# Second layer's attention: the last two diagonal key tiles of a group taken as one step

## The chip, the cores and the metric

The kernel runs on one core of one Trainium2 chip. The metric is the device time of one execution in microseconds; the time before is the median of three runs. The engines are PE (TensorE, matmuls), ACT (ScalarE), DVE (VectorE), POOL (GpSimd) and SP (SyncE, which issues DMAs). They run side by side and wait for each other only through semaphores; each takes its own instructions in the order in which they are written.

## The reference

The program is a stack of four layers, each an attention-like part and a feed-forward part, each added to the residual `x`. The change is in the attention of the second layer (called L1 in the code), on one sequence of T = 2048 tokens of width D = 128:

```python
B, T, _ = x.shape
qkv = x @ w_qkv
q, k, v = jnp.split(qkv, [H * HD, H * HD + G * HD], axis=-1)      # H = 16 heads, G = 4 key heads, HD = 8
q, k = _rope(_l2_qk_norm(q)), _rope(_l2_qk_norm(k))
k = jnp.repeat(k, HPG, axis=2); v = jnp.repeat(v, HPG, axis=2)    # HPG = 4 query heads share a key head
scores = jnp.einsum('bhqd,bhkd->bhqk', q, k) / sqrt(HD)
scores = where(causal, scores, -1e30)
out = jnp.einsum('bhqk,bhkd->bhqd', softmax(scores), v)
return out.reshape(B, T, H * HD) @ w_o
```

Since q and k have unit length, the scores are small and the kernel takes no maximum out of the softmax: it exponentiates the scores, sets the masked ones to zero, and divides by the sum at the end.

## The kernel before

`l1_attention` calls `l1_qkv` (projection, norm, rotation, splitting of q and k into bf16 parts) and then `l1_core`, which holds everything the change touches.

The constants are P = 128 (a key tile, and the partitions), BANK = 512 (a block of queries, and the float32 columns of one PSUM bank), TPB = 4 key tiles per block and NB = 4 blocks. A *group* is one block b of 512 queries and one index h of the four query heads that share a key head; the four key heads g are worked on together, on four sets of 32 partitions. So there are 16 groups, in the order (b, h). Group (b, h) needs the key tiles t = 0 to 4(b+1) - 1. Each tile was one *step*: 4, 8, 12 or 16 steps per group, 160 in all, the list `pairs`. The last four tiles of a group lie on the diagonal. There only the queries from the tile's first key on matter, so `width(b, t)` is 512, 384, 256, 128 for them, and the first 128 of these columns must be masked.

The work of a step m, by engine:

- **qk(m)**, PE, L1397: 12 matmuls (three bf16 parts by four key heads) into the score ring `psS`, which has three slots of two banks. A step uses two slots, 2m and 2m+1 modulo 3, each with two key heads. PE waits first until the first exponential of step m-1 is done.
- **exp**, ACT, L1457: two ACTIVATEs per step, one per slot, from PSUM to the ring `prob` of six slots in SBUF. A shape 128x1024 in the profile is two key heads of 512 columns; 128x768, 128x512 and 128x256 are the widths 384, 256 and 128. An ACTIVATE also waits until the pv of three steps before is done.
- **mask**, POOL, L1471: on diagonal steps only, two products per step with the 0/1 triangle `causal_k`, on the first 128 columns of each key head (128x256).
- **pv(m)**, PE, L1413: 8 matmuls in the trace (four in the code, each in float32 and shown as two) that add V times the probabilities into `psO`. V has a column of ones, so that the softmax sums come out with it. PE waits for the masks or for the exponentials of the step, and at tile 0 of a group until DVE has copied the group before out of `psO`.

PE's order is written out by hand: at position s it issues qk(s), then pv(s - 2) (`LAG = 2`). At position last + 3, with last the last step of a group, it also issues `sums` (L1425), which spreads the softmax sums over partitions; at positions last + 6 to last + 9 after the fourth group of a block it issues the output projections (L1433), one each.

DVE ends each group: it copies `psO` to `zs` (L1485), takes the reciprocal of the sums (L1489), multiplies (L1491), and only then may copy the next group's `psO`. After each block it adds the projected rows to X (L1478).

The change doesn't touch ring sizes, `LAG`, the sums, the projections or DVE's part. It touches what a step is (`pairs`), and with it qk, pv, exp and mask.

Of the kernel before, what the change touches and what calls it, by code (L numbers as in the profile page):

```python
# [18 lines left out]
ALU = mybir.AluOpType  # L19
# [3 lines left out]
P = 128  # L23
# [3 lines left out]
BANK = 512  # L27
NB = T // BANK
TPB = BANK // P
# [4 lines left out]
def bcast(ap, shape):  # L34

    return ap.broadcast_to(shape)
# [1318 lines left out]
def l1_core(nc, sp, QS, KS, V, W, X, K, H, G, HD):  # L1355

    HPG = H // G
    Q = P // G
    RING = 6
    prob = sp.sb("prob", [P, RING, 2 * BANK])  # L1360
# [5 lines left out]
    psS = sp.ps("scores", [P, 3, 2 * BANK])  # L1366
    psO = sp.ps("outs", [P, BANK])
    psD = sp.ps("sums_and_y", [P, BANK])

    groups = [(b, h) for b in range(NB) for h in range(HPG)]  # L1370
    pairs = [(b, h, t) for b, h in groups for t in range(TPB * (b + 1))]
    last_of = {(b, h): m for m, (b, h, t) in enumerate(pairs)}
    diagonal = [t >= TPB * b for b, h, t in pairs]
    masks_to = [2 * sum(diagonal[:m + 1]) for m in range(len(pairs))]
    LAG = 2
    names = "wo_loaded spread_set qk_done exp_done mask_done pv_done z_copied den_ready rden_ready z_done y_ready y_added".split()
    S = {n: sp.sem(n) for n in names}

    def width(b, t):
        return min(BANK, (b + 1) * BANK - t * P)  # L1380

    with nc.Block() as block:
        @block.sync
        def _(sync):
            sync.dma_start(wo[:, :, :], W["l1_w_o"]).then_inc(S["wo_loaded"], 16)

        @block.tensor
        def _(pe):
            def qk(m):
                b, h, t = pairs[m]  # L1390
                w = width(b, t)
                if m >= 1:
                    pe.wait_ge(S["exp_done"], 2 * m - 1)
                for r in range(3):
                    for g in range(G):
                        rows = slice(g * Q, (g + 1) * Q)
                        last = nc.tensor.matmul(psS[:, (2 * m + g // 2) % 3, g % 2 * BANK:g % 2 * BANK + w], KS[rows, r, t * P:(t + 1) * P],  # L1397
                                                QS[rows, h, (b + 1) * BANK - w:(b + 1) * BANK], start=(r == 0), stop=(r == 2))
                        if r == 2 and g % 2 == 1:
                            last.then_inc(S["qk_done"], 1)  # L1400

            def pv(m):
                b, h, t = pairs[m]
                w = width(b, t)
                if t == 0 and m > 0:
                    pe.wait_ge(S["z_copied"], groups.index((b, h)))
                if diagonal[m]:
                    pe.wait_ge(S["mask_done"], masks_to[m])
                else:
                    pe.wait_ge(S["exp_done"], 2 * m + 2)  # L1410
                for g in range(G):
                    n = 2 * m + g // 2
                    last = nc.tensor.matmul(psO[g * Q:(g + 1) * Q, BANK - w:BANK], V[:, t, g, :], prob[:, n % RING, g % 2 * BANK:g % 2 * BANK + w],  # L1413
                                            start=(t == 0), stop=(t == TPB * b + TPB - 1), skip_group_check=True)
                last.then_inc(S["pv_done"], 1)

            def sums(k):
                if k == 0:
                    pe.wait_ge(S["spread_set"], 2)
                elif k % HPG == 0:  # L1420
                    pe.wait_ge(S["y_added"], k // HPG)
                else:
                    pe.wait_ge(S["rden_ready"], k)
                pe.wait_ge(S["z_copied"], k + 1)
                nc.tensor.matmul(psD[:, :], spread[:, :, :].rearrange("p h d -> p (h d)"), zs[:, :], start=True, stop=True).then_inc(S["den_ready"], 1)  # L1425

            def project(b, j):
                if j == 0:
                    if b == 0:
                        pe.wait_ge(S["wo_loaded"], 16)  # L1430
                    pe.wait_ge(S["z_done"], HPG * (b + 1))
                for h in range(HPG):
                    last = nc.tensor.matmul(psD[:, j * D:(j + 1) * D], ZT[:, b % 2, h, j * P:(j + 1) * P], wo[:, h, :], start=(h == 0), stop=(h == HPG - 1))  # L1433
                last.then_inc(S["y_ready"], 1)

            after = {last_of[bg] + LAG + 1: k for k, bg in enumerate(groups)}
            for s in range(len(pairs) + 2 * LAG + 4 + TPB):
                if s < len(pairs):
                    qk(s)
                if 0 <= s - LAG < len(pairs):  # L1440
                    pv(s - LAG)
                if s in after:
                    sums(after[s])
                for j in range(TPB):
                    if s - 3 - j in after and after[s - 3 - j] % HPG == HPG - 1:
                        project(after[s - 3 - j] // HPG, j)

        @block.scalar
        def _(act):
            for n in range(2 * len(pairs)):  # L1450
                b, h, t = pairs[n // 2]
                w = width(b, t)
                act.wait_ge(S["qk_done"], n + 1)
                if n >= RING:
                    act.wait_ge(S["pv_done"], (n - RING) // 2 + 1)
                two = "p (j c) -> p j c"
                nc.scalar.activation(prob[:, n % RING, :].rearrange(two, j=2)[:, :, 0:w], psS[:, n % 3, :].rearrange(two, j=2)[:, :, 0:w], ACT.Exp,  # L1457
                                     scale=HD ** -0.5).then_inc(S["exp_done"], 1)

        @block.gpsimd  # L1460
        def _(pool):
            nc.gpsimd.memset(spread[:, :, :], 0.0).then_inc(S["spread_set"], 1)
            pool.wait_ge(S["spread_set"], 1)

            nc.gpsimd.affine_select(out=spread[:, :, :], in_=spread[:, :, :], compare_op=ALU.not_equal, fill=1.0, base=-HD,
                                    pattern=[[-Q, G], [0, Q]], channel_multiplier=1).then_inc(S["spread_set"], 1)
            for n in range(2 * len(pairs)):
                if diagonal[n // 2]:
                    pool.wait_ge(S["exp_done"], n + 1)
                    v = prob[:, n % RING, :].rearrange("p (j c) -> p j c", j=2)[:, :, 0:P]  # L1470
                    nc.gpsimd.tensor_tensor(v, v, bcast(K.causal_k[:, :].unsqueeze(1), [P, 2, P]), ALU.mult).then_inc(S["mask_done"], 1)  # L1471

        @block.vector
        def _(dve):
# [1928 lines left out]
```

## Time and profile before

| | |
|---|---|
| Median of 3 runs | 3739.62 us (3737.28 to 3740.67) |
| Profiled execution | 3737.84 us, its span 3735.5 us |
| Mean granted PE clock | 0.935 |
| Busy share over the span | PE 85%, DVE 64%, POOL 50%, ACT 47% |
| ACT, L1457 (exp) | 320 ACTIVATEs, 266.3 us busy, mean 894 ns |
| POOL, L1471 (mask) | 128, 91.1 us busy, mean 738 ns |
| PE, L1413 (pv) | 1280 matmuls, 151.0 us busy |
| `l1_core` | from 1650.2 to 1975.1 us of the span |

How to read the rows below. A row of the busy view gives a stretch and its length, then for PE, PE's weight loads, DVE, ACT and POOL the busy microseconds and the number of instructions, then the granted PE clock, the share of DMA and its rate. A row of the timeline gives the start, the time from the first start to the last end of x alike instructions in a row, engine, line, operation, output and inputs, shape, number, and in brackets the idle time ahead of it on its engine with the instruction that ended it. A row of the groups gives the same names, the count, then the busy time in us and the mean duration of one in ns, then the idle time before and what ended it. Matmul ends are modelled, and a matmul still drains while the next one is issued, so starts are surer than ends.

### The profile page before, as it was taken

To read this page: it belongs to the slowest core of one execution; us is meant where nothing else is said; L and a number is where in the kernel's file an instruction comes from. 1 tells how busy PE (TensorE), PEld (TensorE's weight loads), DVE (VectorE), ACT (ScalarE), POOL (GpSimd) and SP (SyncE) were. 2 spreads that over 40 slices of the span, in tenths; PEclk is the share of its full clock that TensorE was granted. 3 is DMA by queue.
4 is the path that set the end of the run, shared out by engine and by line. 5 is a ranking of instruction groups with operands and counts; after the bars stand their busy time and mean duration, and the time that the engine had idled before them with its cause. 6 is when DMAs were issued, how large, how long until landed. Compare 5 with 4: busy or idle time off the path is not lost. (4 is left out here: it accounts for less than half of the span.)

```text
span 3735.5 us, 52239 instructions
## 1 busy us (share of the span) xinstructions
PE 3164.6 (85%) x19641; PEld 1725.9 (46%) x19641; DVE 2382.3 (64%) x3808; ACT 1741.6 (47%) x2873; POOL 1884.6 (50%) x1355
## 2 busy tenths in 40 slices
PE   5999999999977798949997998677678777897998
PEld 3333333333323498922223333455447456445665
DVE  6876877777624698852114444999876676687112
ACT  2223333333335476748892223767366465233332
POOL 3567777777782587743122443555553442355000
PEclk9999999999998899979998999788799999897899
DMA  1000000000000000000001001000000100000000
GB/s 44 1 1 1 1 1 1 1 1 1 1 1 26 1 1 2 1 5 2 1 2 54 0 0 40 10 1 1 3 1 7 36 1 8 31 6 10 37 0 11
DMA packets 23511, 33.26 MB, mean 9 GB/s; under 512 B 9530, under 2 KB 19492, under 8 KB 22308
## 3 DMA queue, kind: packets, MB, share of 16 engines
q1 hardware_dynamic: 23268, 30.02, 2.5%
q8 instruction: 153, 2.51, 0.3%
q14 instruction: 90, 0.74, 0.1%
HBM read 28.24 MB, written 1.05 MB: 8 GB/s over the span
## 5 line engine op out<-in xcount | busy, mean ns | idle before, releaser
L576 POOL TENSOR_TENSOR prob_sum<-prob_sum,prob 128x1024 f32<-128x1024 f32 (+3 forms) x264 | 527.6, 1998 | 138.4 <-ACT prob L503 116.6
L503 ACT ACTIVATE prob<-ring 128x1024 f32<-128x1024 f32 (+1 forms) x320 | 287.0, 897 | 650.8 <-PE ring L400 650.8
L669 DVE TENSOR_REDUCE bank_max<-ring 128x2 f32<-128x1024 f32 (+2 forms) x320 | 334.6, 1057 | 58.4 <-PE ring L461 52.5
L416 PE MATMUL outs<-prob,v 128*64 128x512 f32 (+3 forms) x1280 | 304.7, 554 | 20.3 <-POOL prob L606 20.3
L397 PE MATMUL ring<-q,k 64*128 64x512 f32 (+3 forms) x1280 | 313.6, 567 | 7.7 <-issue 3.9
L1457 ACT ACTIVATE prob<-scores 128x1024 f32<-128x1024 f32 (+3 forms) x320 | 266.3, 894 | 42.7 <-PE scores L1397 42.5
L1024 POOL TENSOR_TENSOR all_sums<-sim_tile 128x1024 f32<-128x1024 f32 x128 | 248.0, 1968 | 60.6 <-DVE picked L1108 36.2
L1142 PE MATMUL weights<-diag_rz,picked 128*128 128x128 f32 x2048 | 243.2, 280 | 38.6 <-ACT diag_rz L1052 23.3
L1142 PEld LDWEIGHTS weights<-diag_rz,picked 128*128 128x128 f32 x2048 | 237.3, 195 | 43.4 <-ACT diag_rz L1052 23.8
L1848 POOL TENSOR_TENSOR hidden<-hidden,weight_rows 128x512 f32<-128x512 f32 x108 | 135.5, 1269 | 175.1 <-DVE hidden L1876 89.2
L1471 POOL TENSOR_TENSOR prob<-prob,causal_k 128x256 f32<-128x256 f32 x128 | 91.1, 738 | 220.2 <-ACT prob L1457 220.0
L2093 PE MATMUL y<-wo_gated,prods 128*128 128x128 f32 x512 | 108.2, 349 | 100.6 <-DVE prods L2198 100.6
L1046 ACT ACTIVATE all_exps<-all_sums,neg_best 128x512 f32<-128x512 f32 x256 | 170.5, 681 | 28.0 <-DVE picked L1108 22.6
L397 PEld LDWEIGHTS ring<-q,k 64*128 64x128 f32 x1280 | 101.7, 185 | 168.4 <-issue 114.5
L1108 DVE SCALAR_TENSOR_TENSOR picked<-all_sums,best,all_exps 128x512 f32<-128x512 f32 x256 | 176.6, 735 | 3.2 <-PE weights L1142 2.1
L1872 DVE TENSOR_TENSOR silu<-sigmoid,gate 128x512 f32<-128x512 f32 (+1 forms) x108 | 74.1, 686 | 153.5 <-ACT sigmoid L1811 153.5
L1660 DVE SCALAR_TENSOR_TENSOR X<-y,expert_weights,X 128x128 f32<-128x128 f32 x128 | 36.0, 344 | 207.6 <-PE y L1627 207.6
L1811 ACT ACTIVATE sigmoid<-gate 128x512 f32<-128x512 f32 (+1 forms) x108 | 64.3, 596 | 221.6 <-PE up L1752 221.6
L2439 POOL TENSOR_TENSOR prob<-prob,rden 128x1536 f32<-128x1536 f32 x32 | 88.1, 2752 | 155.2 <-DVE rden L2563 155.2
L1650 ACT ACTIVATE hidden<-gate,b 128x512 f32<-128x512 f32 x128 | 88.0, 687 | 151.8 <-PE gate L1617 151.6
L1413 PE MATMUL outs<-prob,v_and_ones 128*32 128x512 f32 (+3 forms) x1280 | 151.0, 544 | 1.2 <-POOL prob L1471 1.1
L2093 PEld LDWEIGHTS y<-wo_gated,prods 128*128 128x128 f32 x512 | 93.5, 257 | 125.3 <-DVE prods L2198 119.7
(509 smaller groups left out, 7446.0 us busy)
## 6 DMA issues: line engine op xcount, KB each, us to landing
rope_tables<-const_xpos SPq DMA_DIRECT2D x2, 2048.0 KB, 7.2
w_all<-in_L_ffn_W SPq DMA_DIRECT2D x2, 2048.0 KB, 11.3
taps_of_channel<-in_l_taps SPq DMA_DIRECT2D x1, 2048.0 KB, 7.5
w_all<-in_L_ffn_Wd SPq DMA_DIRECT2D x1, 1728.0 KB, 15.9
w_all<-in_L_ffn_Wg SPq DMA_DIRECT2D x1, 1584.0 KB, 6.9
w_all<-in_L_ffn_Wu SPq DMA_DIRECT2D x1, 1584.0 KB, 10.8
wqkv<-in_L_ffn_wqkv SPq DMA_DIRECT2D x2, 768.0 KB, 8.8
X<-in_L_attn_resid_pre SPq DMA_DIRECT2D x1, 1024.0 KB, 4.9
```

Of the source, the lines that this page charges most:

```text
L397: nc.tensor.matmul(ps[:, h * BANK:h * BANK + w], k32[r, p % 2, k * P:(k + 1) * P], q32[r, p % 2, cols], start=True, stop=False)
L416: last = nc.tensor.matmul(psZ[r, BANK - w:BANK], V[:, p % 2, k, r], prob[:, n % PROBS, h * BANK:h * BANK + w], start=(k == 0), stop=(k == ...
L503: nc.scalar.activation(prob[:, n % PROBS, :].rearrange(two, h=2)[:, :, 0:w], ring(("qk", n)).rearrange(two, h=2)[:, :, 0:w], ACT.Exp).then ...
L576: nc.gpsimd.tensor_tensor(total[:, :, BANK - w:BANK], before[:, :, BANK - w:BANK], prob[:, n % PROBS, :].rearrange(two, h=2)[:, :, 0:w], A ...
L669: nc.vector.tensor_reduce(bmax[:, :, t, j], both[:, :, 0:w], axis=AX_X, op=ALU.max).then_inc(S["dve_used"], 1)
L1024: nc.gpsimd.tensor_tensor(sums[:, n % RING, :].rearrange("p (i j) -> p i j", j=NK), bcast(simt[:, u % 2, h, :].unsqueeze(2), [P, NK, NK]), ...
L1046: nc.scalar.activation(psE[:, m % RING, :], sums[:, n % RING, i * BANK:(i + 1) * BANK], ACT.Exp, bias=nmax[:, u % 2, h:h + 1]).then_inc(S[ ...
L1108: nc.vector.scalar_tensor_tensor(out=picked[:, n % RING, half], in0=sums[:, n % RING, half], scalar=best[:, u % 2, h, TOP - 1:TOP], in1=ps ...
L1142: last = nc.tensor.matmul(psW[:, u % 2, e // TPB, (e % TPB) * P:(e % TPB + 1) * P], picked[:, n % RING, e * P:(e + 1) * P], diag[:, n % RI ...
L1413: last = nc.tensor.matmul(psO[g * Q:(g + 1) * Q, BANK - w:BANK], V[:, t, g, :], prob[:, n % RING, g % 2 * BANK:g % 2 * BANK + w], start=(t ...
L1457: nc.scalar.activation(prob[:, n % RING, :].rearrange(two, j=2)[:, :, 0:w], psS[:, n % 3, :].rearrange(two, j=2)[:, :, 0:w], ACT.Exp, scal ...
L2093: last = nc.tensor.matmul(psY[:, b, j * D:(j + 1) * D], prod[:, i, t * P:(t + 1) * P], wog[i // 2][:, u, :], start=(u == 0 and j == 0 and ...
```

## The change

`key_steps(b)` now lists the steps of a group, each a list of parts (tile, column offset). All tiles but the last two are steps of one part at offset 0. The last two, of widths 256 and 128, are one step with two parts: columns 0 to 255 and 256 to 383 of each key head's bank. Such a step has 24 qk matmuls ahead of its first exponential's release (in the order part, then r, then g), two exponentials of 384 columns per key head (128x768), two masks that act on two runs of 128 columns per key head, and the pv matmuls of both tiles. Groups have 3, 7, 11 or 15 steps, 144 in all. Semaphore counts, positions of `sums` and `project`, ring slots and `LAG` follow the new list by the same formulas.

```diff
--- before.py
+++ after.py
@@ -1367,10 +1367,15 @@
     psO = sp.ps("outs", [P, BANK])
     psD = sp.ps("sums_and_y", [P, BANK])
 
+    def key_steps(b):
+
+        end = TPB * (b + 1)
+        return [[(t, 0)] for t in range(end - 2)] + [[(end - 2, 0), (end - 1, 2 * P)]]
+
     groups = [(b, h) for b in range(NB) for h in range(HPG)]
-    pairs = [(b, h, t) for b, h in groups for t in range(TPB * (b + 1))]
-    last_of = {(b, h): m for m, (b, h, t) in enumerate(pairs)}
-    diagonal = [t >= TPB * b for b, h, t in pairs]
+    pairs = [(b, h, parts) for b, h in groups for parts in key_steps(b)]
+    last_of = {(b, h): m for m, (b, h, parts) in enumerate(pairs)}
+    diagonal = [parts[0][0] >= TPB * b for b, h, parts in pairs]
     masks_to = [2 * sum(diagonal[:m + 1]) for m in range(len(pairs))]
     LAG = 2
     names = "wo_loaded spread_set qk_done exp_done mask_done pv_done z_copied den_ready rden_ready z_done y_ready y_added".split()
@@ -1379,6 +1384,9 @@
     def width(b, t):
         return min(BANK, (b + 1) * BANK - t * P)
 
+    def step_width(b, parts):
+        return parts[-1][1] + width(b, parts[-1][0])
+
     with nc.Block() as block:
         @block.sync
         def _(sync):
@@ -1387,31 +1395,35 @@
         @block.tensor
         def _(pe):
             def qk(m):
-                b, h, t = pairs[m]
-                w = width(b, t)
+                b, h, parts = pairs[m]
                 if m >= 1:
                     pe.wait_ge(S["exp_done"], 2 * m - 1)
-                for r in range(3):
-                    for g in range(G):
-                        rows = slice(g * Q, (g + 1) * Q)
-                        last = nc.tensor.matmul(psS[:, (2 * m + g // 2) % 3, g % 2 * BANK:g % 2 * BANK + w], KS[rows, r, t * P:(t + 1) * P],
-                                                QS[rows, h, (b + 1) * BANK - w:(b + 1) * BANK], start=(r == 0), stop=(r == 2))
-                        if r == 2 and g % 2 == 1:
-                            last.then_inc(S["qk_done"], 1)
+                for t, off in parts:
+                    w = width(b, t)
+                    for r in range(3):
+                        for g in range(G):
+                            rows = slice(g * Q, (g + 1) * Q)
+                            at = g % 2 * BANK + off
+                            last = nc.tensor.matmul(psS[:, (2 * m + g // 2) % 3, at:at + w], KS[rows, r, t * P:(t + 1) * P],
+                                                    QS[rows, h, (b + 1) * BANK - w:(b + 1) * BANK], start=(r == 0), stop=(r == 2))
+                            if (t, off) == parts[-1] and r == 2 and g % 2 == 1:
+                                last.then_inc(S["qk_done"], 1)
 
             def pv(m):
-                b, h, t = pairs[m]
-                w = width(b, t)
-                if t == 0 and m > 0:
+                b, h, parts = pairs[m]
+                if parts[0][0] == 0 and m > 0:
                     pe.wait_ge(S["z_copied"], groups.index((b, h)))
                 if diagonal[m]:
                     pe.wait_ge(S["mask_done"], masks_to[m])
                 else:
                     pe.wait_ge(S["exp_done"], 2 * m + 2)
-                for g in range(G):
-                    n = 2 * m + g // 2
-                    last = nc.tensor.matmul(psO[g * Q:(g + 1) * Q, BANK - w:BANK], V[:, t, g, :], prob[:, n % RING, g % 2 * BANK:g % 2 * BANK + w],
-                                            start=(t == 0), stop=(t == TPB * b + TPB - 1), skip_group_check=True)
+                for t, off in parts:
+                    w = width(b, t)
+                    for g in range(G):
+                        n = 2 * m + g // 2
+                        at = g % 2 * BANK + off
+                        last = nc.tensor.matmul(psO[g * Q:(g + 1) * Q, BANK - w:BANK], V[:, t, g, :], prob[:, n % RING, at:at + w],
+                                                start=(t == 0), stop=(t == TPB * b + TPB - 1), skip_group_check=True)
                 last.then_inc(S["pv_done"], 1)
 
             def sums(k):
@@ -1448,8 +1460,8 @@
         @block.scalar
         def _(act):
             for n in range(2 * len(pairs)):
-                b, h, t = pairs[n // 2]
-                w = width(b, t)
+                b, h, parts = pairs[n // 2]
+                w = step_width(b, parts)
                 act.wait_ge(S["qk_done"], n + 1)
                 if n >= RING:
                     act.wait_ge(S["pv_done"], (n - RING) // 2 + 1)
@@ -1467,8 +1479,9 @@
             for n in range(2 * len(pairs)):
                 if diagonal[n // 2]:
                     pool.wait_ge(S["exp_done"], n + 1)
-                    v = prob[:, n % RING, :].rearrange("p (j c) -> p j c", j=2)[:, :, 0:P]
-                    nc.gpsimd.tensor_tensor(v, v, bcast(K.causal_k[:, :].unsqueeze(1), [P, 2, P]), ALU.mult).then_inc(S["mask_done"], 1)
+                    d = len(pairs[n // 2][2])
+                    v = prob[:, n % RING, :].rearrange("p (j u c) -> p j u c", j=2, c=2 * P)[:, :, 0:d, 0:P]
+                    nc.gpsimd.tensor_tensor(v, v, bcast(K.causal_k[:, :].unsqueeze(1).unsqueeze(1), [P, 2, d, P]), ALU.mult).then_inc(S["mask_done"], 1)
 
         @block.vector
         def _(dve):
```

## Rows read from the trace of the kernel before

**Rows 1.** Busy time in the stretch of `l1_core`, with neighbours left out

```profile
1650.20:1975.10 324.90, 289.19 (x3360) 81.81 (x3360) 78.56 (x52) 267.58 (x321) 91.58 (x130) 0.98 0.01 2
```

**Rows 2.** Timeline, ACT, then all engines, at a late group's end

```profile
1925.17 4.33 ACT L1457 ACTIVATE prob<-scores 128x1024 f32<-128x1024 f32 x6
...
1927.19 4.89 POOL L1471 TENSOR_TENSOR prob<-prob,causal_k 128x256 f32<-128x256 f32 x7 [0.19 <-ACT prob L1457]
...
1927.87 0.51 PE L1397 MATMUL scores<-q_partsT,k_partsT 32*128 32x256 bf16 x12
...
1928.31 1.06 PE L1413 MATMUL outs<-prob,v_and_ones 128*32 128x512 f32 x8
...
1929.31 0.35 PE L1397 MATMUL scores<-q_partsT,k_partsT 32*128 32x128 bf16 x12
...
1929.58 0.85 PE L1413 MATMUL outs<-prob,v_and_ones 128*32 128x384 f32 x8
...
1930.37 0.83 PE L1397 MATMUL scores<-q_partsT,k_partsT 32*128 32x512 bf16 x12
...
1931.12 0.64 PE L1413 MATMUL outs<-prob,v_and_ones 128*32 128x256 f32 x8
1931.23 3.88 ACT L1457 ACTIVATE prob<-scores 128x1024 f32<-128x1024 f32 x4 [0.88 <-PE scores L1397]
...
1932.31 0.83 PE L1397 MATMUL scores<-q_partsT,k_partsT 32*128 32x512 bf16 x12 [0.55 <-ACT prob L1457]
...
1933.07 0.43 PE L1413 MATMUL outs<-prob,v_and_ones 128*32 128x128 f32 x8
1933.56 0.69 DVE L1485 COPY z_sums<-outs 128x512 f32<-128x512 f32 x1 [22.52 <-PE outs L1413]
...
1934.25 0.83 PE L1397 MATMUL scores<-q_partsT,k_partsT 32*128 32x512 bf16 x12 [0.76 <-ACT prob L1457]
```

**Rows 3.** Groups of instructions by shape: ACT's smaller exponentials, POOL's products

```profile
L1457 ACT ACTIVATE prob<-scores 128x1024 f32<-128x1024 f32 x224 | 217.1, 1021 | 31.9 <-PE scores L1397 31.7
...
L1471 POOL TENSOR_TENSOR prob<-prob,causal_k 128x256 f32<-128x256 f32 x128 | 91.1, 738 | 220.2 <-ACT prob L1457 220.0
...
L1457 ACT ACTIVATE prob<-scores 128x768 f32<-128x768 f32 x32 | 24.3, 822 | 1.1 <-PE scores L1397 1.1
...
L1457 ACT ACTIVATE prob<-scores 128x512 f32<-128x512 f32 x32 | 17.4, 595 | 1.2 <-PE scores L1397 1.2
...
L1457 ACT ACTIVATE prob<-scores 128x256 f32<-128x256 f32 x32 | 10.5, 381 | 8.6 <-PE scores L1397 8.6
...
L576 POOL TENSOR_TENSOR prob_sum<-prob_sum,prob 128x1024 f32<-128x1024 f32 x168 | 401.5, 2390 | 125.6 <-ACT prob L503 116.6 <-POOL prob_sum L576 0.9
...
L1848 POOL TENSOR_TENSOR hidden<-hidden,weight_rows 128x512 f32<-128x512 f32 x108 | 135.5, 1269 | 175.1 <-DVE hidden L1876 89.2 <-ACT weight_rows L1830 85.9
```

**Rows 4.** Timeline behind the last projection of the first block

```profile
1702.58 0.61 PE L1397 MATMUL scores<-q_partsT,k_partsT 32*128 32x512 bf16 x8 [0.76 <-ACT prob L1457]
```

**Rows 5.** Timeline of the short groups: the loop over DVE, and its exit

```profile
1676.43 0.69 DVE L1485 COPY z_sums<-outs 128x512 f32<-128x512 f32 x1
...
1677.17 1.07 PE L1413 MATMUL outs<-prob,v_and_ones 128*32 128x512 f32 x8
...
1679.23 0.34 PE L1397 MATMUL scores<-q_partsT,k_partsT 32*128 32x128 bf16 x12
1679.34 3.36 DVE L1489 RECIPROCAL rden<-sums_and_y 128x512 f32<-128x512 f32 x1 [2.21 <-PE sums_and_y L1425]
...
1680.29 0.83 PE L1397 MATMUL scores<-q_partsT,k_partsT 32*128 32x512 bf16 x12
...
1683.55 0.69 DVE L1485 COPY z_sums<-outs 128x512 f32<-128x512 f32 x1
...
1684.93 1.07 PE L1413 MATMUL outs<-prob,v_and_ones 128*32 128x512 f32 x8
```

**Rows 6.** Timeline of the last group's end: its last pv

```profile
1962.34 0.42 PE L1413 MATMUL outs<-prob,v_and_ones 128*32 128x128 f32 x8 [0.73 <-POOL prob L1471]
```

## The prediction

> **What bounds the kernel now.** The program runs its layers one after another, so only the stretch of `l1_core` matters, 1650.2 to 1975.1 us of a span of 3735.5 us. I read four views: the busy times of that stretch, its groups of instructions by shape, and two timelines, one across the end of a late group, one across the short groups at the start.
>
> The first says that PE is busy 289 of 324.9 us and ACT 268, at a granted clock of 0.98: neither is idle for long, and neither alone explains the length [rows 1]. The timeline does. In the middle of a group a step costs 1.94 us (1932.31 to 1934.25), which is ACT's two exponentials; PE issues qk in 0.76 us and pv in 1.00 us (1928.31 to 1929.31) and waits out the rest, about 0.18 us [rows 2]. At the end of a group this turns: the exponentials shrink with the tile, but PE, which takes its work in the written order qk(s), pv(s-2), must still get through the wide pv of two steps before. From qk(14) at 1927.87 it issues without a pause: 0.44 for qk(14), 1.00 for pv(12), 0.27 for qk(15), 0.79 for pv(13), so qk of the next group's tile 0 (call it qk(0')) goes out at 1930.37. ACT, done with tile 15, idles 0.88 us before 1931.23 [rows 2]. So **at each group's end PE's queue ahead of qk(0') sets the time**. Then come 1.18 us of room beside ACT behind each of qk(0') and qk(1'), in which pv(14) and pv(15) issue in only 0.57 and 0.36 (their busy 0.64 and 0.43 less the 0.07 by which pv(12)'s busy time of 1.07 is longer than its 1.00) [rows 2].
>
> **What the change does to that order.** Matmuls keep their number and widths. Tiles 14 and 15 become one step c: qk(c) is 24 matmuls, pv(c) 16. Steps fall from 160 to 144, ACTIVATEs from 320 to 288 (32 of 512 and 32 of 256 columns become 32 of 768), masks from 128 to 96. One step fewer between tile 13 and the next group means that pv(13) no longer stands ahead of qk(0') but behind it.
>
> Retold on the same group [rows 2, 3]:
> - qk(c) goes out at 1927.87 and takes 0.44 + 0.27 = 0.71, so pv(12) starts at 1928.58 and PE is free at 29.58 (+1.00).
> - The first exponential of c needs the last but two of the 24 matmuls. qk(0') takes 0.76 to issue and its exponential follows 0.86 after its start, so 0.10 lies between; hence 27.87 + 0.71 + 0.10 = 28.68. ACT was free at 28.41 (29.50 less 0.54 and 0.54 for the two 128x512 ones), so it waits 0.27. It ends at 28.68 + 0.82 = 29.50.
> - qk(0') waits for that: qk(1') goes out 0.06 after its exponential ends (31.23 + 1.02 = 32.25), so 29.56. PE's 29.58 is the later. **qk(0') moves from 1930.37 to 1929.58: 0.79 us.**
> - Does the gain hold? First exponential of 0' at 30.44, qk(1') at 31.52. Between, pv(13) needs 0.79 of 1.18. Then pv(c) at 32.28 needs 0.57 + 0.36 = 0.93 of 1.18; qk(2') follows at 33.46, against 34.25: still 0.79.
>
> The 0.79 is thus PE work put where PE was idle.
>
> **The mask** is what pv(c) waits for. POOL is done with tile 13 at 1927.19 + 3 x 0.70 = 29.29 [rows 2], before the first exponential of c ends, and starts about 29.58. No row shows this operation (two runs of 128 columns in each of two halves, 512 columns in all). From below a 256-column mask of today, 0.73; from above the 1024-column product of L576, 2.39. The nearest row is L1848, a product 512 wide, 1.27 [rows 3], and I take that. Two masks end at 32.12, 0.16 before pv(c) wants them; up to 1.32 each they cost nothing. DVE's copy of the outputs (0.69, 0.06 after pv ends, as at 1933.56) would end at 34.03; pv(0') wants it at 34.22. Cover 0.15 to 0.2 us both times, thin.
>
> At no cost besides: ring and PSUM slots. Each step still takes two of three score buffers and two of six probability buffers. No DMA is touched. The stall where the sums matmuls stand in PE's queue comes at the same distance from the group's end, and stays.
>
> **The sum over the stage**, with k the group, 0 to 15.
> - k = 5 to 14, ten ends like the above: 7.9.
> - k = 4 has the projections of the first block in PE's queue. Each stands between two steps, so that PE is behind ACT there and masks and exponentials are early; only after the last of them does PE wait once, 0.76 before qk at 1702.58 [rows 4]. With c the same matmuls stand in a queue one step shorter and run on without that wait: 0.76, and 0.79 at most.
> - k = 0 to 3, the short groups. Their period is 7.12 us between copies (1676.43 to 1683.55), and it is a loop that has no exponential in it: copy 0.69, pv(0') from 1677.17 and the sums behind it until 1679.34, reciprocal 3.36, product, copy again [rows 5]. c cannot shorten that. What stays is the start-up ahead of the loop, at a lower clock: between 0 and one group's 0.79; I take 0.5. At its exit qk of the next block goes out at the place of qk(15), 1.06 earlier, but pv(0') then waits for the copy that ends at 1684.24, so it starts at 84.29 and not 84.93: 0.64.
> - k = 15, the tail. Nothing follows to fill PE, so the end is masks, then pv. Today pv(15) starts at 1962.34 when the last mask is done and takes 0.42 [rows 6]. Then the masks end at 1959.79 + 2.54 = 62.33 (everything 30.21 later than in the group above: 1932.08, where POOL's seven masks end [rows 2], plus 30.21 is 62.29, and pv(15) starts 0.05 later), pv(c) starts at 62.38 and takes 1.00: a loss of 0.62. With the mask at 0.73 this is a gain of 0.45, at 2.39 a loss of 2.9.
>
> Gain 7.9 + 0.76 + 0.5 + 0.64 - 0.62 = **9.2 us**. The profiled execution took 3737.84 us (span 3735.5, and 2.3 around it), so 3728.6; the median of the runs is 1.8 above it, 3739.62, so **3730.4 us**.
>
> **A rule against it.** ACT is busy 268 of 325 us and its handoff decides when PE goes on [rows 1, 2]. The Trainium skill ("Perfetto Trace Analysis", Optimizing Scalar/DVE Operations) says that grouping pays where the engine is saturated (it gives about 93 ns per ScalarE instruction on SBUF), and that where it isn't but makes bubbles elsewhere, work is done sooner in smaller pieces. Estimated from that page, grouping gives 32 x 93 ns = 3.0 us and no more, and the coarser handoff speaks against any; by that the time would be about 3736.6. The rows show both halves, and the coarser handoff only as 0.27 us of ACT's waiting.
>
> **Rivals.**
> 1. *Only ACT's fixed cost comes back.* By busy time the two old shapes take 17.4 + 10.5 us, and 32 more of the third would take 24.3: 3.6 [rows 3], less 0.6 of tail: 3.0, so 3736.6. It is what the rule above would bring about. This holds if qk(0') is not released earlier, say because the 24 matmuls come later than their parts add up to. For it: the two conditions of qk(0') lie within 0.02 us, so any delay of either counts in full. Against: 0.8 us of delay in 1.7 is much.
> 2. *The mask gives nothing*: 1.46 each, two of today's. Then pv(c) is 0.28 late, the copy ends at 34.31 and pv(0') is 0.14 late. Each end yields 0.65, the tail loses 1.0: 7.15 + 1.14 - 1.0 = 7.3, so 3732.3.
> 3. *Slower: the broken-up pattern makes the mask a bound.* At 2.39 pv(c) starts at 34.42, qk(2') at 35.35, pv(0') 2.0 late: 1.21 lost at each of 11 ends, 2.9 in the tail, 1.1 gained: +15.0, so 3754.6. It decides from 1.76 us per mask on (below, the 0.79 outweighs it). For it: the cover is thin and no row shows the pattern. Against: today's mask already reads its second operand broadcast over two separate runs, at 0.73 for 256 columns.
>
> **How the numbers follow.** Forecast 0.66, rival 1 0.15, rival 2 0.13, rival 3 0.06. What a measurement of this kernel can tell from no change is about 0.2%, 7.5 us: below 3732.1 is faster. The forecast lies 1.7 us inside; I give 0.60 of its 0.66 to faster, half of rival 2, nothing of rival 1: 0.66. Slower 0.06, the rest 0.28. Range: below, 3727, from the sum with start-up 0.79 and a short mask, 10.5 us, and 1.7 for the spread of three runs (3.4 wide); above, 3736.8, which takes in rivals 1 and 2 and leaves out 3.
>
> **What would show it.** Of after: 768-column exponentials 64 in number at 0.82; the mask of 512 columns near 1.27; the idle time of ACT before the next group's first exponential down from 0.88 to about 0.33, with 0.27 before c's; pv(13) behind qk(0'); the distance of two late groups' copies 0.79 shorter; that of the short groups unchanged near 7.1. Wrong would be: a mask over 1.32, pv(0') waiting for the copy, or a period that shrank by much less than 0.79.

## The result, and the profile after

The changed kernel takes 3726.03 us, the median of six runs (3723.8 to 3730.07), against 3737.99 us for six runs of the kernel before (3731.78 to 3740.67). The ratio is 0.9969, with a 95% interval of 0.9959 to 0.9979, so it is faster by 0.2 to 0.4%. Timed a second time (five and nine runs), the ratio was 0.9963, 0.9949 to 0.9977. The forecast was 3730.4, a gain of 9.2 us, with a range of 3727.0 to 3736.8: the direction and the mechanism came true, the time lies 1.0 us below the range, so the range was missed.

The profiled execution took 3726.11 us, its span 3724.3. The stage of `l1_core`, from the first qk to the last add to X, took 324.67 us before and 314.65 after: 10.0 us shorter. Its busy row, with columns as in [rows 1]:

```profile
1649.00:1963.80 314.80, 286.32 (x3360) 85.25 (x3360) 78.42 (x52) 265.31 (x289) 87.79 (x98) 0.97 0.01 2
```

PE, ACT and POOL have 2 to 4 us less work each; the stage lost 10. Of PE's share 2.9 us is busy time and 7.2 us is idle time, so it was mostly waiting that went. The shapes, where the rows before were those of [rows 3]:

```profile
L1469 ACT ACTIVATE prob<-scores 128x1024 f32<-128x1024 f32 x224 | 217.1, 1021 | 29.7 <-PE scores L1407 29.6
...
L1469 ACT ACTIVATE prob<-scores 128x768 f32<-128x768 f32 x64 | 48.5, 815 | 3.6 <-PE scores L1407 2.7
L1484 POOL TENSOR_TENSOR prob<-prob,causal_k 128x256 f32<-128x256 f32 x64 | 47.4, 754 | 209.1 <-ACT prob L1469 208.9
L1484 POOL TENSOR_TENSOR prob<-prob,causal_k 128x512 f32<-128x512 f32 x32 | 40.0, 1271 | 3.5 <-ACT prob L1469 2.0
```

The 512-column mask, which no row before showed, takes 1.27 us. ACT's total idle time ahead of the 128x1024 shape hardly changed (31.9 to 29.7 us), which hides two movements. At tile 0 of the groups in blocks 2 and 3 it fell from 7.1 to 1.9 us. In the short groups it rose from 2.8 to 5.0, as the wait that stood ahead of the old 128x256 shape now stands ahead of tile 0. The waits behind the sums matmul (0.87 us in each group from k = 4 on) and behind the projections stay.

The timeline across a late group's end, to be read against [rows 2] (subtract 11.7 us from the starts there to lay the two on each other at the first row of qk). A row that merges several instructions carries the shape of the first: the five POOL masks are three of 256 columns and then the two of 512, and the 24 matmuls of qk(c) are twelve of 256 columns and twelve of 128.

```profile
1915.48 4.78 POOL L1484 TENSOR_TENSOR prob<-prob,causal_k 128x256 f32<-128x256 f32 x5 [0.19 <-ACT prob L1469]
...
1916.16 0.67 PE L1407 MATMUL scores<-q_partsT,k_partsT 32*128 32x256 bf16 x24
...
1916.77 1.06 PE L1425 MATMUL outs<-prob,v_and_ones 128*32 128x512 f32 x8
...
1917.77 0.83 PE L1407 MATMUL scores<-q_partsT,k_partsT 32*128 32x512 bf16 x12
...
1918.52 0.85 PE L1425 MATMUL outs<-prob,v_and_ones 128*32 128x384 f32 x8
1918.63 5.82 ACT L1469 ACTIVATE prob<-scores 128x1024 f32<-128x1024 f32 x6 [0.24 <-PE scores L1407]
...
1919.71 0.83 PE L1407 MATMUL scores<-q_partsT,k_partsT 32*128 32x512 bf16 x12 [0.33 <-ACT prob L1469]
...
1920.46 0.86 PE L1425 MATMUL outs<-prob,v_and_ones 128*32 128x256 f32 x16
1921.39 0.69 DVE L1498 COPY z_sums<-outs 128x512 f32<-128x512 f32 x1 [22.05 <-PE outs L1425]
...
1921.65 0.83 PE L1407 MATMUL scores<-q_partsT,k_partsT 32*128 32x512 bf16 x12 [0.33 <-ACT prob L1469]
```

Read it from qk(c) at 1916.16. The wide pv(12) follows at 1916.77, then at once qk of the next group at 1917.77; pv(13), the row of 128x384, has moved behind it, to 1918.52. From qk(c) to qk(0') it is 1.61 us, where [rows 2] has 2.50 between qk(14) and qk(0'), and ACT waits 0.24 us in place of 0.88. The slots behind qk(0') and qk(1') have filled up: PE still waits 0.33 us before each next qk. Mask, copy and pv(0') keep out of each other's way as the ledger had it: pv(c) starts at 1920.46, right behind the issue of qk(1') and 0.20 us after its masks are done (the five POOL masks end at 1920.26).

A table of where the stage's 10.0 us came from, by the starts of the sixteen sums matmuls in both traces:

| stretch | forecast | measured |
|---|---|---|
| start-up and short groups, to the sums of k = 2 | 0.5 | 0.69 |
| exit to block 1, to the sums of k = 3 | 0.64 | 0.63 |
| k = 4, with the projections | 0.76 | 1.08 |
| k = 5 to 14, ten ends | 7.9 | 8.94 (0.89 or 0.90 each) |
| tail | -0.62 | -1.32 |
| sum | 9.2 | 10.0 |

### The profile page after: what moved, and what is told of

Same layout as the page of the kernel before. It is cut to its first block and busy times, and to the rows that moved or that the text cites. A ratio compares the mean times of both kernels' runs of the same rounds, so it can differ in the third digit from the quotient of the medians.

```text
span 3724.3 us, 52112 instructions
## 1 busy us (share of the span) xinstructions
PE 3156.3 (85%) x19610; PEld 1731.9 (47%) x19641; DVE 2380.5 (64%) x3808; ACT 1739.0 (47%) x2841; POOL 1879.1 (50%) x1323
## 5 line engine op out<-in xcount | busy, mean ns | idle before, releaser
L1469 ACT ACTIVATE prob<-scores 128x1024 f32<-128x1024 f32 (+1 forms) x288 | 264.0, 975 | 33.3 <-PE scores L1407 32.3
L1484 POOL TENSOR_TENSOR prob<-prob,causal_k 128x256 f32<-128x256 f32 (+1 forms) x96 | 87.3, 926 | 212.6 <-ACT prob L1469 210.9
```

## The experiments

Two theories were set against each other. *Order*: merging takes one step out, so that pv(13) falls behind qk(0') into time in which PE was idle. *Fixed cost*: ACT and POOL run fewer and longer instructions. For all of the kernels the stage's length is read from the profile, where the same kernel repeats: 314.65 and 314.67 us for after, 324.67 and 324.95 for before. Most of these kernels were executed only once, and the stage is under a tenth of the program, so their whole times (3725 to 3757 us) decide little. The code below is cut to the lines that matter; `...` and dropped context lines mark the cuts.

### pv13_first: the order undone, the merging kept

```diff
+                def merged(m):
+                    return 0 <= m < len(pairs) and len(pairs[m][2]) == 2 and pairs[m][0] >= 1
+                two_parts, behind_two = merged(s), merged(s - 1)
-                if 0 <= s - LAG < len(pairs):
+                if 0 <= s - LAG < len(pairs) and not behind_two:
                     pv(s - LAG)
+                if two_parts:
+                    pv(s - 1)
```

> The changed kernel with one thing undone: in blocks 1 to 3, pv of tile 13 (the 384-wide one) is issued right behind pv of tile 12, ahead of the next group's first qk, as it stood before the change; exponentials and masks stay merged. The stage (first qk to the last add to X) took 324.67 us before and 314.65 after. Order theory (the gain is pv(13) put into PE's idle slot behind qk(0')): qk(0') goes out 0.79 us later at each of k = 5 to 14, the group period of the last block goes from 29.32 back to 30.1, and the stage takes about 322.8 us. Fixed-cost theory (the gain is that ACT and POOL run fewer, longer instructions): nothing comes back, the stage stays at 314.7 to 315.

Measured: the stage 321.44 us, 6.8 more than after; distances between late copies 30.01 in place of 29.31. Timeline of a late end in this kernel:

```profile
1921.92 0.67 PE L1407 MATMUL scores<-q_partsT,k_partsT 32*128 32x256 bf16 x24
...
1922.52 1.76 PE L1425 MATMUL outs<-prob,v_and_ones 128*32 128x512 f32 x16
...
1924.21 0.83 PE L1407 MATMUL scores<-q_partsT,k_partsT 32*128 32x512 bf16 x12
...
1925.08 4.91 ACT L1475 ACTIVATE prob<-scores 128x1024 f32<-128x1024 f32 x5 [0.94 <-PE scores L1407]
1926.16 0.83 PE L1407 MATMUL scores<-q_partsT,k_partsT 32*128 32x512 bf16 x12 [1.11 <-ACT prob L1475]
```

Both pv stand ahead of qk(0') again, ACT's wait is back at 0.94, and PE idles 1.11 where pv(13) had been. The order theory holds: with all the merging in place, two thirds of the gain (6.8 of 10.0 us) go with one batch of eight matmuls. What merging alone still gives at a late end is 0.20 us (30.21 before the change, 30.01 here). The reverse kernel, pv(13) moved without any merging, was not run. The move was worth 0.70 per end and not 0.79: the two pv behind each other take 1.69 us to issue (1922.52 to 1924.21), not 1.00 + 0.79. That 0.10 meets us again below.

### masks_split and masks_twice: how much cover the mask has

```diff
-                    v = prob[...].rearrange("p (j u c) -> p j u c", j=2, c=2 * P)[:, :, 0:d, 0:P]
-                    nc.gpsimd.tensor_tensor(v, v, bcast(causal_k, [P, 2, d, P]), ALU.mult).then_inc(S["mask_done"], 1)
+                    for u in range(d):
+                        v = prob[...].rearrange("p (j u c) -> p j u c", j=2, c=2 * P)[:, :, u, 0:P]
+                        last = nc.gpsimd.tensor_tensor(v, v, bcast(causal_k, [P, 2, P]), ALU.mult)
+                    last.then_inc(S["mask_done"], 1)
```

> The changed kernel with the merged step's mask issued as two products of 128x256 in place of one of 128x512; everything else as after the change. Order theory: two products take 2 x 0.73 = 1.46 us per half, so the masks end 0.38 us later, 1920.64 in place of 1920.26 in the group that was followed, and pv(c) goes out about 0.23 us late, which PE's idle time of 0.33 before qk(2') and the cover of the copy swallow: periods unchanged at 29.32, only the tail 0.38 longer, the stage 315.0 us. A theory in which the mask is at its limit: each end 0.23 to 0.38 longer, the stage 318 to 319 us. Fixed-cost theory: 32 more POOL instructions, 1 us or more spread over the groups.

Measured: the stage 314.71 us, the distances between late copies 29.30 to 29.32 and those of block 2 21.55 or 21.56, as in after. Two of the old products in a row are what the rival "the mask gives nothing" supposed, and nothing is lost at any group's end. They do delay pv(c): it starts 0.89 us behind qk(1') in place of 0.75, and PE's idle time before qk(2') shrinks from 0.33 to 0.20. That idle time swallows it.

```diff
+                    for i in range(2 if d == 2 and b >= 1 else 1):      # the second waits for the first
+                        nc.gpsimd.tensor_tensor(v, v, bcast(causal_k, [P, 2, d, P]), ALU.mult)
```

> The changed kernel with each mask of a merged step in blocks 1 to 3 done twice (0 and 1 times themselves, so the values stay), which makes a mask 2.6 us in place of 1.27: the third rival of the prediction. By the prediction's ledger pv(c) is 2.6 us late, qk(2') 2.2, pv(0') 2.4, at each of 11 ends, and the tail 2.6: the stage takes about 343 us, 29 more than after and 19 more than before. If masks were covered more widely than that ledger says: 2.6 for the tail alone, 317 us.

Measured: the stage 348.49 us. In the timeline of this kernel PE stands still for the masks ahead of pv(c):

```profile
1797.13 5.17 POOL L1492 TENSOR_TENSOR prob<-prob,causal_k 128x512 f32<-128x512 f32 x4
...
1799.07 0.83 PE L1409 MATMUL scores<-q_partsT,k_partsT 32*128 32x512 bf16 x12 [0.33 <-ACT prob L1471]
...
1802.35 0.86 PE L1427 MATMUL outs<-prob,v_and_ones 128*32 128x256 f32 x16 [2.45 <-POOL prob L1492]
```

The period of block 2 grows from 21.55 to 23.81, by 2.26, where the ledger said 2.36. So a mask that is too long is paid at every end, at the price that the third rival's ledger gives; the mask of the change, 1.27 us, is not that long. Its threshold of 1.76 us was not tested. The stage is 5 us above what was expected, because three ends in block 1 and three in block 3 cost 3.4 to 3.7 us each, counted between sums. Just before each of these six sums the granted clock is at 0.50 for a few us, and never in block 2 (the clock is the last but two of the columns):

```profile
1715.40:1718.70 3.30, 3.30 (x36) 0.71 (x24) 0.69 (x1) 1.01 (x2) 0.00 (x0) 0.50 0.02 5
1753.00:1885.90 132.90, 115.68 (x1342) 33.86 (x1334) 23.60 (x15) 109.56 (x118) 39.42 (x40) 1.00 0.01 1
1886.10:1889.40 3.30, 3.30 (x21) 0.59 (x14) 1.27 (x2) 1.94 (x2) 0.00 (x0) 0.50 0.02 5
1950.90:1954.20 3.30, 3.30 (x21) 0.70 (x10) 0.48 (x1) 1.94 (x2) 0.00 (x0) 0.50 0.00 0
```

PE stands still for 2.45 us at the ends of block 2 too, so this wait alone does not bring the clock down; what does is open.

### short_two_steps: merging left out in two short groups

```diff
+        if b == 0 and h in (1, 2):
+            return [[(t, 0)] for t in range(end)]
```

> The changed kernel with groups k = 1 and 2 (block 0, the short ones) left at four steps. Loop theory (their period is copy, pv, sums, reciprocal, product on PE and DVE, with no exponential in it): the distances between copies stay 7.12 to 7.13 us and the stage 314.65 within 0.1. Fixed-cost theory: two groups lose the 0.2 to 0.5 us each that the merging gave them, 315.1 to 315.6.

Measured: distances between copies 7.24 and 7.23 in place of 7.13 and 7.12, 0.2 us in all. The stage is 314.09, since in this execution the sums of the tail ran at the full clock (below). So merging is worth 0.1 us in a short group, not 0.9. The loop theory had expected nothing at all, the fixed-cost theory 0.2 to 0.5. The 0.1 is in the product on DVE, which takes 0.80 us there as it did before the change, and 0.69 in after. A mask on POOL runs beside it in both kernels; why the product is shorter in one is not shown.

### wait_between: what the missing 0.10 of qk(c) is

```diff
                 for t, off in parts:
                     w = width(b, t)
+                    if off:
+                        pe.wait_ge(S["exp_done"], 2 * m - 1)
```

> The changed kernel with one more wait of PE between the two qk parts of a merged step, on a semaphore value that has long been reached. The prediction sized the 24 matmuls as 0.44 + 0.27 = 0.71 us of issue, from rows where each dozen stands behind other work, and they took 0.61. If the 0.10 is the price of a batch behind a wait, it comes back: qk(c) 0.71, the group period of the last block 29.41 in place of 29.31, the stage 1.1 us longer, 315.8. If it is the price of changing over from pv to qk matmuls (another type, other rows of the array), nothing changes: 0.61, 29.31, 314.0 to 314.7.

Measured: qk(c) still issues in 0.60 us (1915.19 to 1915.79), the period is 29.31, the stage 314.63. A satisfied wait costs PE nothing that can be seen. That leaves the change from one kind of matmul to the other, for which the traces speak without proving it. Twelve qk of 128 columns take 0.27 us of issue behind a pv in [rows 2], and 0.17 behind twelve other qk; pv(13) takes 0.79 behind a qk and 0.69 behind a pv; pv of tiles 14 and 15 takes 0.57 + 0.36 in two batches and 0.79 in one (0.86 busy less 0.07). Each time a batch joined to one of its kind is 0.10 to 0.14 us shorter.

### last_two_steps and tail_filled: the tail

```diff
+        if (b, h) == (NB - 1, HPG - 1):
+            return [[(t, 0)] for t in range(end)]
```

> The changed kernel with the last group (b = 3, h = 3) alone left at 16 steps. From qk of tile 14 to the last add to X the stage took 16.94 us before and 18.26 after. Clock theory (the wait for one long mask leaves PE idle for 1.78 us, after which the granted clock is at half and the sums matmuls take 2.04 us in place of 1.10): all of it comes back, the stage takes 313.3 us, and the granted clock is 1.00 while the sums run. If the sums were slow for another reason than PE's wait: only the 0.3 us by which pv ends later comes back, 314.3 us.

```diff
+                if s == len(pairs) + 1:      # ahead of the last pv; waits first that the sums of k = 14 are read
+                    for i in range(7):
+                        nc.tensor.matmul(psD[:, :], KS[:, 0, 0:P], QS[:, 0, 0:BANK], start=True, stop=True)
```

> The changed kernel with seven more bf16 matmuls of 512 columns into the sums' bank (whose content nothing reads any more) in the last group, while PE waits for the last mask. Clock theory (PE's wait of 1.78 us there brings the granted clock to half before the sums): the sums run at the full clock, 1.10 us in place of 2.04, and the stage takes 313.7 us; the projections behind may lose up to 0.6 of it, as in the kernel whose last group had 16 steps. If the clock falls there anyway: 314.6 to 314.7.

The tail of after, and its clock in the busy view:

```profile
1949.62 0.86 PE L1425 MATMUL outs<-prob,v_and_ones 128*32 128x256 f32 x16 [1.78 <-POOL prob L1484]
1950.54 0.69 DVE L1498 COPY z_sums<-outs 128x512 f32<-128x512 f32 x1 [21.90 <-PE outs L1425]
...
1951.38 2.04 PE L1437 MATMUL sums_and_y<-z_sums,spread_sums 128*128 128x512 f32 x2 [0.91 <-DVE z_sums L1498]
```

```profile
1951.30:1953.50 2.20, 2.04 (x2) 0.50 (x2) 0.04 (x1) 0.00 (x0) 0.00 (x0) 0.50 0.00 0
```

The sums run at half the clock (0.50 is 1.2 GHz), 2.04 us in place of the 1.10 of before. Measured: with the last group unmerged the stage is 313.97 us, pv ends 0.31 earlier and the sums take 1.10, but the clock is low for longer under the projections, which take 6.00 us in place of 5.41. With the filler the stage is 314.18: sums 1.10, projections 5.85. The first lies between its two expectations (313.3 and 314.3), the second within the allowance of the clock theory (313.7, and up to 0.6 more). But neither shows that PE's wait of 1.78 us brings the clock down: in `short_two_steps` and `sums_in_four`, whose tails are instruction for instruction that of after, and in `copy_ahead`, whose tail is the same up to the sums, the wait is the same and the sums ran at the full clock, in 1.10 us; in two executions of after, in `pv13_first`, `masks_split`, `masks_twice` and `wait_between` at half. This view is of `short_two_steps`:

```profile
1951.40:1952.60 1.20, 1.10 (x2) 0.29 (x2) 0.04 (x1) 0.00 (x0) 0.00 (x0) 1.00 0.00 0
```

What is shown is that the tail loses 0.3 us up to the copy, and another 0.9 when the clock happens to fall before the sums. What decides that stays open. It also means that two stages can differ by up to 0.9 us for this reason alone, so small effects are read from the distances between copies.

### sums_in_four: the next stall, attacked in pieces

```diff
+                    parts = 4 if groups[k][0] >= 1 and groups[k][1] < HPG - 1 else 1    # at four successive positions
+                    c = slice(part * BANK // parts, (part + 1) * BANK // parts)
-                nc.tensor.matmul(psD[:, :], spread, zs[:, :], start=True, stop=True)
+                nc.tensor.matmul(psD[:, c], spread, zs[:, c], start=True, stop=True)
```

> The changed kernel with the sums matmul of nine groups (k = 4 to 6, 8 to 10, 12 to 14) issued as four of 128 columns at four successive positions in place of one of 512. ACT stands idle 0.87 us per group where the sums stand in PE's queue (1.05 us of issue against PE's slack of 1.94 - 0.76 - 1.00 = 0.18 per step). Slack theory: a float32 matmul of 128 columns takes 0.27 us (a projection of four of them 1.09), so each of four steps overruns by 0.09, 0.36 in place of 0.87, and nine groups give 4.6 us: the stage takes 310.0 us. If each piece also pays the load of its weights (0.19): 0.46 per piece, 1.1 per group, and the stage takes 316 to 317.

Measured: the late periods are 29.38 in place of 29.31, the stage 314.67 with a tail that was 1.0 us shorter by the clock. No gain. Timed, it is 3724.03 us, ratio 0.9953 to before (0.9939 to 0.9966), the lowest median of the kernels timed more than once and still not to be told from after's 0.9969 and 0.9963: a difference of 2 us between whole times means nothing here. The timeline of one piece in this kernel:

```profile
1924.14 1.06 PE L1425 MATMUL outs<-prob,v_and_ones 128*32 128x512 f32 x8
1925.14 0.30 PEld L1441 LDWEIGHTS sums_and_y<-z_sums,spread_sums 128*128 128x128 f32 x2 [0.84 <-issue]
1925.14 0.49 PE L1441 MATMUL sums_and_y<-z_sums,spread_sums 128*128 128x128 f32 x2
...
1925.56 0.83 PE L1407 MATMUL scores<-q_partsT,k_partsT 32*128 32x512 bf16 x12
```

A piece holds PE for 0.42 us, not 0.27, and the step becomes 2.17 us long (the next qk is at 1927.73), 0.23 over ACT's 1.94: four times 0.23 is 0.92, a little over the 0.87 that was to go. The 0.27 was read from projections, which stand in batches of eight; alone between other matmuls the same shape pays 0.15 more.

### after_again and before_again: the rest of the time

> The changed kernel itself, timed again. In the two profiles the stage became 10.0 us shorter, the whole execution 11.2 in the spans and 11.6 by the ratio of the timed runs. Stage theory: nothing outside the stage changes, the surplus of 1 to 2 us is spread between executions, and the ratio tends to 1 - 10.0/3738 = 0.9973. Theory of an effect outside the stage: the ratio stays at 0.9969 or below, and stretches before or after the stage are again shorter by 1 to 2 us.

> The kernel before, profiled and timed once more as a kernel of its own. Stage theory: its stage takes 324.7 us as in the first profile, and its other stretches move by 1 to 3 us from one execution to the next (the changed kernels' stages began between 1648.7 and 1653.5 us, before's at 1650.35), so that the surplus of the timed ratios (0.9969 and 0.9963, where 10.0 us are 0.9973) needs no cause. Theory of an effect outside: the second GEGLU stretch takes 37.6 us here and 34.6 in all changed kernels, the front of the fourth layer 92.9 against 94.3, the experts 242.3 against 240.9, the last projection 4.7 against 6.5, all again as in the first profile of before.

Both are the kernels themselves. after_again: 3726.35 us (3722.69 to 3733.24), ratio 0.9963; its stage 314.67 us. before_again: 3739.09 us, ratio to the other runs of before 1.0004 (0.9995 to 1.0012); its stage 324.95. The stretches that differed between the first two profiles, the second GEGLU (37.6 against 34.6 us), the front of the fourth layer, the experts, were in before_again 34.6, 97.4 and 241.0: like after, or farther off. So they don't belong to the change. Outside the stage the text of all kernels is the same, and its time in thirteen profiles is 3406.8 to 3417.8 us; the two of before are 3410.8 and 3415.8, the two of after 3409.7 and 3414.1. The stage accounts for 10.0 us; that the timed ratios say 11.6 and 14 (with intervals that both hold 10.0) has no cause in any profile, and is left at that.

### copy_ahead: a version that follows from the loop

```diff
+    zs = sp.sb("z_sums", [P, 2, BANK])              # two buffers
                 nc.vector.reciprocal(rden[:, c], psD[:, c]).then_inc(S["rden_ready"], 1)
+                if k + 1 < HPG:
+                    copy(k + 1)                     # ahead of the product
                 nc.vector.tensor_tensor(ZT[:, b % 2, h, c], zs[:, k % 2, c], rden[:, c], ALU.mult)
+    # last group: reciprocal and product in two halves of columns, projections into psO
```

> The changed kernel with two more edits on DVE: for groups k = 1 to 3 the outputs are copied into a second buffer before the product of the group before (the copy leaves the loop's end), and in the last group reciprocal and product run in halves, so that the first two projections start under the second half. Loop theory: the three distances between short groups' reciprocals go from 7.13 to 6.3 us (the product of 0.69 and its two gaps leave the loop), the exit gains 0.4 more, the tail 2.0: the stage takes about 309.9 us, up to 0.6 more or less by where the granted clock falls in the tail; the time about 4.8 us under after's. If the short groups are held by PE or ACT instead, only the tail gains: 312.7.

Measured: the stage 309.60 us, 15.1 below before and 5.05 below after. Of the 5.05, 2.3 come in the short groups (from the first qk to the sums of k = 3 it is 34.25 us in after and 31.90 here) and 2.75 in the tail, of which up to 0.9 is again the sums at the full clock. The expected 0.4 at the exit did not come, and the third turn became 0.43 us shorter where the others gave 0.87. So 309.60 against the expected 309.9 is in part luck. DVE's timeline through two turns of the loop:

```profile
1666.01 3.36 DVE L1514 RECIPROCAL rden<-sums_and_y 128x512 f32<-128x512 f32 x1 [2.21 <-PE sums_and_y L1437]
1669.36 0.69 DVE L1501 COPY z_sums<-outs 128x512 f32<-128x512 f32 x1
1669.97 0.79 DVE L1518 TENSOR_TENSOR zT<-z_sums,rden 128x512 f32<-128x512 f32 x1
1672.27 3.36 DVE L1514 RECIPROCAL rden<-sums_and_y 128x512 f32<-128x512 f32 x1 [1.51 <-PE sums_and_y L1437]
```

The turn is 6.26 us (1666.01 to 1672.27), as the loop's ledger said, which settles what holds the short groups: not exponentials, whose number is that of after. Against before it is timed at 0.9965 (0.9951 to 0.9979), median 3725.43 us: faster than before, but from after, at 0.9969 and 0.9963, these runs can't tell it. Only the stage shows its 5 us.

## Why the prediction was right or wrong

**What bounds the stage: right.** PE's queue ahead of qk(0') was the bound at each late end. pv13_first puts that queue back and two thirds of the gain go.

**The retold end: right in mechanism, one term too large.** qk(c) was taken as 0.44 + 0.27 = 0.71 us of issue, the sum of two batches that stand alone in the rows. It issues in 0.61. Both conditions of qk(0') moved with it, as they lay within 0.02 of each other, so each end yields 0.89 and not 0.79. Ten ends: 1.0 us. This is the step that failed: the term "0.44 + 0.27 = 0.71" in the sum, 0.61 when measured, and with it the 7.9 us for ten ends, which were 8.94. In the projections' queue of k = 4, where PE has no idle time between the projections, the joined pv counts too (0.79 for 0.93), which with the 0.10 makes 0.24 of the 0.32 by which 0.76 became 1.08. The same shift shows in ACT's waits, 0.24 ahead of qk(0')'s exponential in place of 0.33. Ahead of c's it is 0.06 and not 0.27; there the exponential before was also read as ending at 1928.41, and the trace has 1928.52. That misreading cost nothing, as this exponential waits for the matmuls anyway.

**The mask: right.** 1.27 us taken from L1848, 1.27 measured. The cover was called thin, 0.15 to 0.2; masks_split shows that it is enough for two products of 0.73, helped by the shorter pv(c), which gives 0.14 of it back. Rival 2's 0.14 us per end didn't show.

**The short groups: nearly right.** Start-up gave 0.48 against an estimated 0.5 (0.66 against the second profile of before), and the exit 0.63 against 0.64. But two turns of the loop, which the sum put at nothing, became 0.10 and 0.11 us shorter, by DVE's product.

**The tail: half the loss was missed.** Up to the copy it cost 0.30 and not 0.62, mostly by the same joined batches (0.10 in qk(c), 0.14 in pv(c)). The sums at half the clock, 0.94, stood nowhere in the sum; the prediction took every matmul behind pv(c) at its old duration.

**The rule of the Trainium skill** ("Perfetto Trace Analysis", Optimizing Scalar/DVE Operations) would have given 3736.6. Grouping did save ACT 2.3 us of busy time (267.6 to 265.3), 71 ns for each of the 32 instructions saved, where 3.0 had been estimated from the page. The coarser handoff, in smaller pieces the better, cost next to nothing here: ACT's whole wait ahead of the 64 merged and 384-wide exponentials is 3.6 us. What moved most of the time was neither side of the rule, but what stands in PE's queue.

**Rivals.** 1 is refuted by pv13_first and 2 by masks_split. 3's price per end is confirmed by masks_twice, and its condition isn't met at 1.27 us.

**The range failed at its lower end.** It was built from the terms' extremes, 10.5 us, and half the spread of three runs. (These two give 3727.4; 3727 was stated.) But qk(c) had been given a single value without bounds, and the base was itself uncertain: before's median was 3739.62 over three runs and 3737.99 over six. Measured is 3726.03: 1.6 us of the 4.4 by which the forecast was off is the base, 0.8 the stage, the remaining 2.0 the unexplained difference between timed ratio and stage. The 0.8 is small in part by luck: 1.04 for the ten ends, 0.32 for k = 4 and 0.19 for the short groups came on top, and 0.70 in the tail went the other way. The sizes that were wrong in the stage would not have put the time outside by themselves: from the base of 3737.99 the same range would have reached down to 3725.4.

## What to carry to other kernels

Where an engine works through a queue in written order, look at each stage boundary for what stands ahead of the instruction that starts the next stage, and whether the slot behind it is empty: a merge that moves work across that one instruction was worth nearly the whole length of that work here, 0.70 of the 0.79 us of pv(13). With the joined batches it gave 0.9 to 1.1 us at eleven of the sixteen group ends, and only 0.1 where another loop holds the group. That a plain reordering would do the same follows from this account, but no run shows it. When batches of matmuls like these are joined, don't add their lone durations; here each joint took off about 0.1 us. And a forecast of an effect of 0.2 to 0.3% needs the base measured over more than three runs before a range is drawn to the microsecond.

## What the hardware showed that was not expected

- A batch of matmuls joined to one of its kind issues 0.10 to 0.14 us faster than alone (qk 0.17 for 0.27, pv 0.69 for 0.79); an already satisfied wait between them costs nothing that can be seen (0.60 us with it, 0.61 without).
- A lone float32 matmul of 128 columns between other batches holds PE for 0.42 us, in a batch of them 0.27.
- A POOL product over a pattern broken into runs of 128 columns, 512 in all, takes 1.271 us, a contiguous one 1.269.
- The same tail, instruction for instruction, ran its sums matmuls in 1.10 us in some executions and in 2.04 in others, at granted clocks of 1.00 and 0.50. In masks_twice the same 2.45 us standstill of PE was followed by a clock of 0.50 at five group ends and by 1.00 in all of block 2.
